# Two arms for an expert's code, chosen by its token count, and attention results copied out of PSUM before they are normalised

## The edit

1. The router's counts are read into registers of every engine. Each expert's code exists twice, and each engine takes one arm by a branch: an expert with more than 1,024 tokens takes WIDE (first layer in blocks of 363, 363 and 362 slots; second layer 8 tiles of 128 and one of 64), any other takes EVEN (2 blocks of 512; 8 tiles). In the half tile, even hidden blocks go to rows 0 to 63 of PSUM and odd ones to rows 64 to 127; both halves are scattered with an add. The overflow pass now begins at 1,024 slots and runs if an expert has over 1,088 tokens.
2. At the end of a query block VectorE copies both banks of P45 to SBUF (`usb`), which frees them. ScalarE and the multiply work from the copy, one and two steps later. The multiply runs on GpSimd for the first three pairs of heads and on VectorE for the others.

The rest of the diff fits buffers and waits to this.

```diff
-CAP = 1152
+PITCH = 1152
+FULL = 1024
+CAP = 1088
...
+    def choose(self, cond, arms):
+
+        def two(e, eng, a, b):
+            with e.If(cond(eng)):
+                for f in a:
+                    f(e)
+            with e.Else():
+                for f in b:
+                    f(e)
+
+        for eng in ENGINES:
+            a, b = arms[0][eng], arms[1][eng]
+            self.emit(eng, lambda e, eng=eng, a=a, b=b: two(e, eng, a, b))
...
+    usb = [at(f"usb{i}", [128, 1024], F32, o) for i, o in enumerate((o_wv, o_p + 16384, o_qk))]
...
-        if kb == 0:
-            W("tensor", *last_mult[0])
         st, sp = kb == 0, kb == 4 * qt + 3
         p = p_sb[i % 3]
 
@@ -587,28 +607,40 @@
             fn = (lambda t, h=h: t.matmul(
                 P45[:, h * 512 + qo:(h + 1) * 512], v_sb[:, o + h * 64:o + h * 64 + 128],
                 p[:, h * 512:h * 512 + n], start=st, stop=sp))
+            if kb == 0:
+                W("tensor", *last_u[h])
             if h == 0:
                 E("tensor", fn)
             else:
                 v_av[i] = I("tensor", "ST", fn)
         if sp:
-            W("scalar", "ST", v_av[i])
-            W("scalar", *last_mult[0])
-            E("scalar", lambda s: s.activation(rcp[0:64, :], P45[64:128, 0:512], AF.Ln))
-            v_ln = I("scalar", "SS", lambda s: s.activation(rcp[64:128, :], P45[0:64, 512:1024], AF.Ln))
-            W("scalar", "SS", v_ln)
-            v_rx = I("scalar", "SS", lambda s: s.activation(rcp[:], rcp[:], AF.Exp, scale=cneg1[:, 0:1]))
-            W("vector", "SS", v_rx)
-            if dveq:
-                E("vector", lambda v: v.drain())
-            v_m = 0
+            u = usb[0 if hp < 4 else 1 if hp < NPAIR - 1 else 2]
+            W("vector", "ST", v_av[i])
+            W("vector", *u_read[0])
+            for h in range(2):
+                last_u[h] = ("SV", I("vector", "SV", lambda v, h=h: v.tensor_copy(
+                    u[:, h * 512:(h + 1) * 512], P45[:, h * 512:(h + 1) * 512])))
+            pend.append(lambda: normalise(hp, qt, u, last_u[1]))
+
+    def normalise(hp, qt, u, copied):
+        W("scalar", *copied)
+        W("scalar", *u_read[0])
+        E("scalar", lambda s: s.activation(rcp[0:64, :], u[64:128, 0:512], AF.Ln))
+        v_ln = I("scalar", "SS", lambda s: s.activation(rcp[64:128, :], u[0:64, 512:1024], AF.Ln))
+        W("scalar", "SS", v_ln)
+        v_rx = I("scalar", "SS", lambda s: s.activation(rcp[:], rcp[:], AF.Exp, scale=cneg1[:, 0:1]))
+        eng, s = ("gpsimd", "SG") if hp < 3 else ("vector", "SV")
+
+        def times():
+            W(eng, "SS", v_rx)
+            W(eng, *copied)
             for h in range(2):
                 r = slice(h * 64, h * 64 + 64)
-                v_m = I("vector", "SV", lambda v, r=r, h=h: v.tensor_tensor(
+                v_mult[(hp, qt)] = (s, I(eng, s, lambda e, r=r, h=h: e.tensor_tensor(
                     cat[r, hp * S + qt * 512:hp * S + (qt + 1) * 512],
-                    P45[r, h * 512:(h + 1) * 512], rcp[r, :], ALU.mult))
-            v_mult[(hp, qt)] = v_m
-            last_mult[0] = ("SV", v_m)
+                    u[r, h * 512:(h + 1) * 512], rcp[r, :], ALU.mult)))
+            u_read[0] = v_mult[(hp, qt)]
+        later.append(times)
...
+        while later:
+            later.pop(0)()
+        while pend:
+            pend.pop(0)()
...
+    WIDE = ([(t * 128, 128) for t in (0, 1, 2, 3)] + [(FULL, 64)] + [(t * 128, 128) for t in (4, 5, 6, 7)],
+            [(0, 363), (363, 363), (726, 362)])
+    EVEN = ([(t * 128, 128) for t in range(8)], [(0, 512), (512, 512)])
...
+        def scatter(e_, t, v_st, part=0):
...
+            if part:
+                r = slice(64 * part - 64, 64 * part)
+                I("gpsimd", f"SAH{e_}", lambda g: g.indirect_dma_start(
+                    y_h.ap(), bass.IndirectOffsetOnAxis(idx_sb[0:64, e_ * 16 + 8:e_ * 16 + 9], 0),
+                    yacc[r, t * 1024:(t + 1) * 1024], None, compute_op=ALU.add), 16)
+                return
...
-                for k in range(n):
+                v_g = 0
+                for o, n in cols:
                     i = state["h"]
+                    state["h"] += 1
                     bank = PH[i % 4]
-                    if i >= 4:
+                    if i - 4 in geluv:
                         W("tensor", "SS", geluv[i - 4])
-                    v_g = 0
                     for dc in range(NDC):
-                        fn = (lambda t, b=b, hc=hc, dc=dc, k=k, bank=bank: t.matmul(
-                            bank[:, 0:N],
+                        fn = (lambda t, b=b, hc=hc, dc=dc, o=o, n=n, bank=bank: t.matmul(
+                            bank[:, 0:n],
                             w1b[b][:, dc * 512 + (hc % 4) * 128:dc * 512 + (hc % 4 + 1) * 128],
-                            xg[:, dc * CAP + k * N:dc * CAP + (k + 1) * N],
+                            xg[:, dc * PITCH + o:dc * PITCH + o + n],
                             start=(dc == 0), stop=(dc == NDC - 1)))
                         if dc == NDC - 1:
...
+        def emit_y(step, tiles):
...
+                    if rows == 64 and hc % 2 == 0:
+                        continue
                     for half in range(2):
-                        fn = (lambda tt, b=b, hc=hc, t=t, half=half, pt=pt: tt.matmul(
-                            pt[:, half * 512:(half + 1) * 512],
-                            h_sb[:, hc * CAP + t * 128:hc * CAP + (t + 1) * 128],
-                            w2b[b][:, (hc % 4) * 1024 + half * 512:(hc % 4) * 1024 + (half + 1) * 512],
-                            start=(hc == 0), stop=(hc == 15)))
-                        if hc == 15 and half == 1:
-                            v_y = I("tensor", "ST", fn)
-                        else:
-                            E("tensor", fn)
+
+                        for k in ((hc,) if rows == 128 else (hc - 1, hc)):
+                            r = 0 if rows == 128 else 64 * (k % 2)
+                            fn = (lambda tt, b=b, k=k, off=off, rows=rows, r=r, half=half, pt=pt: tt.matmul(
+                                pt[r:r + rows, half * 512:(half + 1) * 512],
+                                h_sb[:, k * PITCH + off:k * PITCH + off + rows],
+                                w2b[b][:, (k % 4) * 1024 + half * 512:(k % 4) * 1024 + (half + 1) * 512],
+                                start=(k * rows < 128), stop=((15 - k) * rows < 128)))
+                            if hc == 15 and half == 1 and k == 15:
+                                v_y = I("tensor", "ST", fn)
+                            else:
+                                E("tensor", fn)
...
+                    scatter(e_, t, evict[i], int(rows == 64))
+                    if len(tiles) == 9 and p == 6:
+                        scatter(e_, 8, evict[i - 2], 2)
                 ylast[step] = v_y
+            if u == 1 and len(tiles) == 9:
+                for eng in ("gpsimd", "vector"):
+                    W(eng, f"SAH{e_}", C[f"SAH{e_}"])
...
+        def either(e_):
+
+            kept = (C, state, geluv, evict, hblk, ylast, gel, w1v, w2v, xgv, v_xr, v_yst)
+            before, late = [dict(d) for d in kept], list(o_late)
+            arms, counts = [], []
+            for shape in (WIDE, EVEN):
+                for d, old in zip(kept, before):
+                    d.clear()
+                    d.update(old)
+                o_late[:] = late
+                main = P.blocks[-1]
+                P.blocks[-1] = {e: [] for e in ENGINES}
+                expert(e_, *shape)
+                arms.append(P.blocks[-1])
+                counts.append(dict(C))
+                P.blocks[-1] = main
+            for s in C:
+                if s == f"SAH{e_}":
+                    continue
+                C[s] = max(c[s] for c in counts)
+                for arm, c in zip(arms, counts):
+                    if c[s] < C[s]:
+                        eng = {"ST": "tensor", "SS": "scalar", "SV": "vector"}[s]
+                        arm[eng].append(lambda e, s=s, n=C[s] - c[s]: e.drain().then_inc(sem[s], n))
+            P.choose(lambda eng: ne_reg[eng][e_] > FULL, arms)
+            state["h"] = state["y"] = 0
+            geluv.clear()
+            geluv.update({k: C["SS"] for k in range(-4, 0)})
+            evict.clear()
+            evict.update({k: C["SV"] for k in range(-2, 0)})
+            ylast[2 * e_ + 1] = C["ST"]
...
+        for e_ in range(NE):
+            if first:
+                either(e_)
+            else:
+                expert(e_, *EVEN)
...
-    ffn(CAP, (S - CAP) // 128, False)
+    ffn(FULL, (S - FULL) // 128, False)
```

More of the change, by code:

```diff
@@ L138, in build_nc @@
     nmxi = small("nmxi", [128, 1], I32)
+    nei = small("nei", [128, 4], I32)
+    gateh = small("gateh", [128, 4])
     unf = small("unf", [128, 64])
@@ L181, in build_nc @@
     w1b = [at(f"w1b{i}", [128, 4096], BF16, o_xn + 8192 * i) for i in range(4)]
-    h_sb = at("h_sb", [128, 16 * CAP], BF16, o_v)
+    h_sb = at("h_sb", [128, 16 * PITCH], BF16, o_v)
```

(135 more changed lines are left out.)

2 lines of the change are left out of this document (removed).

## The computation

```python
xn = _layernorm(x)                              # x: 8 x 2048 x 1024
# causal attention, 16 heads of 64
q, k, v = split(xn @ w_qkv.T)
attn = softmax(where(causal, q @ k.T / 8, -1e30))
a = (attn @ v) @ w_out.T
# mixture of 4 experts, the best 2 of a token's logits count
logits = xn @ wr + br
topk_vals, topk_idx = top_k(logits, 2)
gates = softmax(topk_vals)
h = gelu(xn @ w1[e] + b1[e])                    # 1024 -> 4096
y = h @ w2[e] + b2[e]                           # 4096 -> 1024
c = gelu(b1) @ w2 + b2
f = sum over the token's 2 experts of gate * (y_e - c_e + sum(c))
x = x + a + f
```

## The kernel as it stood

| | |
|---|---|
| time, median of 3 runs | 1791.37 us (1787.82 to 1796.75) |
| the profiled execution: time, span of its slowest core | 1781.67 us, 1780.1 us |
| spans of the 8 cores | 1763.5 to 1780.1 us |
| busy: TensorE, ScalarE, VectorE, GpSimd | 1592.0, 665.5, 457.7, 181.8 us |
| chain that ended last, TensorE's share | 77% |
| chain, largest lines | 28% line 1038, 25% line 1205, 6% line 587 |

### One profiled run, no edit

One profiled execution on the slowest core, in us unless ns is written; L12 is line 12 of the kernel. 1 busy time (PEld: TensorE's weight loads), 2 busy tenths in 40 slices (PEclk: granted clock), 3 DMA queues, 4 the chain that ended last, 5 costly groups with the idle time before them and its releaser, 6 DMA issues.

```text
span 1780.1 us, 23264 instructions; the slowest of 8 cores (1763.5 to 1780.1 us)
## 1 busy us (share of the span) xinstructions
PE 1592.0 (89%) x8256; PEld 729.6 (41%) x8256; DVE 457.7 (26%) x834; ACT 665.5 (37%) x870; POOL 181.8 (10%) x209
## 2 busy tenths in 40 slices
PE   5678867897888789989999999999999999988996
PEld 2332222332222235534644644644644645534642
DVE  3678866222222221111011011011011012122011
ACT  3458766587888562300410410410411401400410
POOL 2000000000100000002012002012020012111011
PEclk9999988998999799999999999999999999999998
DMA  8220000003230647594896934896932886895424
GB/s 238 73 59 1 13 13 1 13 1 60 64 56 1 132 103 191 126 136 100 132 142 106 149 60 100 130 140 109 147 92 32 134 124 91 138 136 87 82 39 69
DMA packets 113865, 161.03 MB, mean 90 GB/s; under 512 B 41813, under 2 KB 74709, under 8 KB 113369
## 3 DMA queue, kind: packets, MB, share of 16 engines
q0 software_dynamic: 66352, 120.60, 42.7%
q1 hardware_dynamic: 47402, 38.91, 8.6%
HBM read 194.09 MB, written 39.85 MB: 131 GB/s over the span
## 4 chain that ended last, share of the span: by engine, by line
PE 77%; ACT 6%; DMA 5%; DVE 5%; issue 3%; DVEq 1%; ACTq 0%; POOL 0%; SPq 0%; POOLq 0%
PE P L1038 28%; PE P L1205 25%; PE P L587 6%; PE P L362 5%; PE P L546 4%; PE P L378 2%; ACT p L563 2%; DMA y<-dst 2%; PE P L1114 2%; DMA gw<-w 2%; DVE cat L607 2%; ACT rcp L600 1%; DVE junk L408 1%; ACT rcp L598 1%; ACT rcp L597 1%
## 5 line engine op out<-in xcount | busy, mean ns | idle before, releaser
L1049 ACT ACTIVATE h_sb<-P,b_sb 128x384 bf16<-128x384 f32 x384 | 223.5, 582 | 819.6 <-PE P L1038 818.5
L1205 PE MATMUL P<-w2b,h_sb 128*128 128x512 bf16 x2304 | 504.6, 380 | 15.5 <-DVE yacc L1220 10.2
L1038 PE MATMUL P<-xg,w1b 128*128 128x384 bf16 x3072 | 506.2, 327 | 4.0 <-DVE cat L607 4.0
L1038 PEld LDWEIGHTS P<-xg,w1b 128*128 128x128 bf16 x3072 | 301.0, 98 | 209.7 <-issue 10.6
L563 ACT ACTIVATE p<-P,cneg,c 128x1024 bf16<-128x1024 f32 (+1 forms) x320 | 336.0, 1076 | 132.1 <-PE P L546 123.4
L1205 PEld LDWEIGHTS P<-w2b,h_sb 128*128 128x128 bf16 x2304 | 223.6, 98 | 296.9 <-issue 33.3
L587 PE MATMUL P<-p,v_sb 128*128 128x512 bf16 (+3 forms) x640 | 182.2, 368 | 61.4 <-DVE cat L607 48.9
L362 PE MATMUL P<-xn_fm,wp 128*128 128x512 bf16 x512 | 151.5, 395 | 14.1 <-ACT v_sb L389 7.2
L1223 DVE SCALAR_TENSOR_TENSOR yacc<-P,gate_sb,yacc 128x1024 f32<-128x1024 f32 x36 | 46.2, 1284 | 455.1 <-PE P L1205 455.1
L1220 DVE TENSOR_SCALAR yacc<-P,gate_sb 128x1024 f32<-128x1024 f32 x36 | 46.2, 1283 | 343.4 <-PE P L1205 336.8
L546 PE MATMUL P<-q,k 64*128 64x512 bf16 (+3 forms) x640 | 119.9, 371 | 14.6 <-ACT p L563 12.6
(11 more groups left out here) (156 smaller groups left out, 624.5 us busy)
## 6 DMA issues: line engine op xcount, KB each, us to landing
w1b<-w POOLq DMA_DIRECT2D x32, 1024.0 KB, 14.3
w2b<-w POOLq DMA_DIRECT2D x32, 1024.0 KB, 18.9
xt<-x SPq DMA_DIRECT2D x8, 1024.0 KB, 18.9
xr<-x SPq DMA_DIRECT2D x16, 512.0 KB, 5.1
y<-xr SPq DMA_DIRECT2D x16, 512.0 KB, 5.6
gw<-w POOLq DMA_DIRECT2D x8, 1024.0 KB, 13.6
y<-dst POOLq DMA_DIRECT2D x16, 512.0 KB, 10.8
wp<-wqk POOLq DMA_DIRECT2D x8, 512.0 KB, 5.2
```

What stands on the lines that cost most here:

```text
L1038: fn = (lambda t, b=b, hc=hc, dc=dc, k=k, bank=bank: t.matmul(bank[:, 0:N], w1b[b][:, dc * 512 + (hc % 4) * 128:dc * 512 + (hc % 4 + 1) * ...
L1049: geluv[i] = I("scalar", "SS", lambda s, hc=hc, k=k, bank=bank, col=col: s.activation(h_sb[:, hc * CAP + k * N:hc * CAP + (k + 1) * N], ba ...
L1205: fn = (lambda tt, b=b, hc=hc, t=t, half=half, pt=pt: tt.matmul(pt[:, half * 512:(half + 1) * 512], h_sb[:, hc * CAP + t * 128:hc * CAP + ...
```

## Forecast, written ahead of the run

The prediction took TensorE to bound the kernel in both attention and the expert layers. It summed 1791 - 75 (experts) - 40 (attention) + 10 (branches) = 1686, likeliest about 1688 us, range 1650 to 1725.

## Timing with the edit

New time over old: 0.9584, so faster.

The change made the kernel faster: 0.9584 of the time before (95% interval 0.9473 to 0.9695), medians 1722.28 and 1794.06 us of 4 runs each. In one execution of each kernel part of the chip ran at a low clock; the ratio leaves those out, the medians do not. The profiled execution took 1707.71 us, with spans of 1683.8 to 1706.1 us on the 8 cores, 1695.5 on average, against 1772.4 before: 76.9 us less. The last matmul of attention starts at 629.6 us on average of the cores where it started at 645.6, so attention gave 16 us of this and the rest, some 61 us, came in the expert stage.

The account below looks back on a forecast made before the run.

Parts of the forecast that it names:

- Experts: Expert layers: 28.1 us less per expert of at most 1,024 tokens, 14 per larger one; 70 to 84 us on the slowest core.
- Half tile: Second expert layer: two 64-column matmuls run side by side, saving another 7.0 us per expert with up to 1,088 tokens.
- Branches: Four branches in the expert stage: about 10 us in all, each somewhat less than 3.3 us.
- a wait of 3.3 us from another place: Attention: the longest of TensorE's 26 waits for the multiply that frees the accumulator, taken as bound for each branch.
- Attention: Attention: nearly all of TensorE's 48.9 us wait for the multiply goes, ScalarE takes a little back; 40 us net.
- Clock: Attention: fewer gaps may raise the granted clock, 0.88 to 0.91 there, a little; no time put on it.
- The feared pass: Expert stage: an expert over 1,088 tokens triggers overflow, about 900 us more, near 2,590 us; chance of slower 0.04.

## Review

### Why the prediction was right, and where it was off

**The main cause.** The kernel is 4% faster mainly because TensorE, which bounds the expert stage, streams fewer columns there: a first-layer step of 62.57 us before takes 59.37 for a large expert and 55.43 for a small one. With the attention change alone the kernel took 0.9891 of the time before; both together 0.9584. So some three quarters of the gain, about 55 of 75 us, come from the experts; the profiles give 61 of 77.

**Experts: predicted 75 us less work, measured about 83 on a core with two large and two small.** The forecast took each small expert (at most 1,024 tokens) at one ninth less, 28 us, and each large one at 64 of 1,152 slots less in both layers, 14 us. A first-layer step went from 62.57 to 55.43 us (small) or 59.37 (large). A small expert drops two tiles of 7.0 us as well: 2 x 7.1 + 2 x 7.0 = 28 us, as forecast. A large one has 2 x 3.2 from the steps and 2 x 3.4 from half tiles of 3.64 us: 13 us. Seven cores had two of each kind, the eighth had one large and three small. The forecast put two or three large ones on the slowest core, 84 or 70 us, and entered 75 in its sum, a little too low.

**Half tile: right.** The half tile lets two matmuls with 64 columns of weights run side by side. Whether they would was read from 32-column ones that took 60 ns each; 32 matmuls of the half tile took 3.64 us against 7.07 for 32 of full width.

**Branches: allowed 10 us, cost about 18.** On core 5 TensorE waited 10.30, 4.16 and 0.62 us at the start of its second to fourth expert, and the step after each of the two longer waits took 1.6 us more: 15.1 + 3.2 = 18.3 us. The allowance took each branch as alike and bounded it by a wait of 3.3 us from another place; what costs is the jumps that are taken and what stands before them. From a large expert to a small one, code jumps twice in a row. With the same large code in both arms the wait of 7.5 to 11.4 us at the second expert stayed, and without a branch it was gone, so it is the branch's. Between two small experts it was the drain that ends the small arm (an instruction that ends only when the engine's queued work has ended): without that drain the 3.8 to 5.8 us there fell to 0.7 or none.

**Attention: predicted 40 us, got 16 to 20.** This is the step that failed. It said that TensorE's wait of 48.9 us for the multiply would go once VectorE copied the results out of PSUM, and that ScalarE would take a little of it back. The wait did fall to 7.0 us (now for the copy), but TensorE's wait on the exponentials rose from 12.6 to 50.8. The chain of Ln, Ln and Exp left TensorE's path to the accumulator and stayed on ScalarE's path to the exponentials: in ScalarE's queue it stands ahead of the next exponential, and it now starts with a wait for two copies of 0.68 us, 43.2 us over 32 blocks. With the three instructions, and the multiply behind them, queued one step later and nothing else changed, attention ended 25.8 us earlier and TensorE's wait on the exponentials was 25.6 us. With the 16 us of the change itself that makes 41.7, about what the forecast had expected of the copy alone. The forecast looked at ScalarE's busy share, 109 of 134 us, and not at the order of its queue. In the first four pairs of heads next to nothing was gained: on core 5 the reciprocal of the sixteenth query block began at 403.20 us before and at 405.29 after. With the three instructions one step later it began at 396.96, so part of this loss has the same cause. The copies stand there in VectorE's queue among the router's work too; how much that adds was not tried.

**Clock: right in direction.** The forecast said that fewer gaps may raise the clock a little. On core 0 the granted clock rose from 0.91 to 0.96 between 400 and 600 us; between 120 and 400 us it was 0.95 before and 0.93 after. How much of the gain this is was not separated.

**The sum.** 75 + 40 - 10 was forecast as about 105 us less, and some 75 came; 1722 lies just inside the upper end of the range of 1650 to 1725, because attention gave half of its term or less. That the experts' work fell by some 8 us more than forecast and the branches cost some 8 us more is luck: the two errors cancel. On the slowest core of the profile two waits in the expert stage are longer as well, which no term of the sum held: 11.1 us for a buffer of line 1235 that a store still held, 10.6 us for a load (2.3 and 6.5 us on the slowest core before). The feared pass for experts of over 1,088 tokens did not run.

### What to carry to other kernels

When a wait is moved off one engine's path, look where the same instructions stand in the next engine's queue: here an instruction that waited held up the exponentials behind it, and one place later was worth more (25.8 us) than the move itself (16). In a stage that one engine fills, work left out can be priced from the row of one step, less what the change itself adds there: of some 83 us of work 55 to 61 came back, with about 18 lost to the branches. Price a branch by the jumps taken in a row and by whether the engine still has queued work while it jumps; put no drain ahead of a jump where the count can ride on the last instruction.

### What was not expected of the hardware

A single taken jump over an arm cost TensorE nothing to 1.0 us where no drain stood ahead of it, and 3.8 to 5.8 us behind a drain. Two in a row cost 7.5 to 12.0 us at the second expert and 4.8 to 8.3 at the fourth, on the two cores that had them there; the reason for the difference is open. The drain is seen in the trace of the changed kernel on core 0 (queue of TensorE's weight loads; ns min/median/max, first and last start):

```profile
L1354 PEldq DRAIN  x2: 4075/4551/5027, 1182.4 to 1418.8; - x2
```

It begins at 1182.4 us, while matmuls run on to 1187.4, and the next matmul starts at 1191.68: TensorE's sequencer had come to the arm's end 5 us early, and the drain took that lead away. The lead is longer than the 4.3 us from there to the next matmul, which fits the 0.7 us or none without the drain.

Packets of the DMA queues that the profile calls "instruction" fall into these waits. On core 0 they moved five in the 9.8 us before the second expert (from 936.5 on), 21 in the 290 us from 640 on, and, in the kernel without a branch, one in 11 us at the same place. That TensorE waited for them is not shown.

The Trainium skill, in "Runtime: NRT & Kernel Launch", section "Instruction fetch mechanics", says that prefetch is sequential and that a taken branch to a target outside the window stalls for a fetch; the waits at jumps and the packets in them agree, though no run here shows that the fetch is what TensorE waits for. In "Advanced Engine Details and Errata", section "Control Flow Timing", the Trainium skill gives about 51 ns for a branch that is always taken and about 108 ns for one that compares first; the 3.8 us and more here are of another size, so these figures do not price a jump over a long arm.

After a wait of 9.77 us the granted clock was at 0.50 to 0.57, in large part the lower level of 1.2 GHz, for some 4 us, and then 1.00 (core 0; busy by engine, clock, DMA share, GB/s):

```profile
946.00:948.00 2.00, 1.70 (x5) 0.62 (x6) 0.00 (x0) 0.00 (x0) 2.00 (x4) 0.50 0.54 39
948.00:950.00 2.00, 2.00 (x7) 0.76 (x6) 0.00 (x0) 0.06 (x1) 0.39 (x1) 0.57 0.95 137
950.00:954.00 4.00, 3.95 (x19) 1.77 (x19) 0.00 (x0) 3.08 (x4) 0.00 (x0) 1.00 1.05 167
```

This is the step of 57.1 in place of 55.4 us: this wait cost its length and 1.7 us more.
